# Integer attention in halves on two engines, values evacuated by ScalarE, biases added ahead, and dummy products in TensorE's gaps

## The edit

The changed kernel does the following.

- VectorE takes the row maxima by quarters and subtracts them by halves (1024 elements). ScalarE clamps each half (as a Relu with the bias -30 x0; the exponent constant loses its 30 in return) and scales it. VectorE rounds, forms the polynomial and multiplies by the powers, half by half. The chain of small constants is shorter.
- ScalarE, not VectorE, evacuates the values into `vbd`.
- The rows `bo0`, `bproj` and `bo1` are added to `x` ahead, by `row_to_x`, and `add_to_x` loses its first pass.
- TensorE gets 16, 6, 8, 5 and 10 more dummy products around the four global maxima. The 22 dummies that were there before the transposes wait for the second count of `sc_round`, which is now the first half's subtraction.

```diff
--- before.py
+++ after.py
@@ -47,6 +47,7 @@
 EPS = 1e-5
 RND = 12582912.0
 TWO23 = 8388608.0
+ROUNDED = 5
 QMAX = 127.0
 TINY = 1e-8
 TILES_A = B * H0 // 2
@@ -510,7 +511,7 @@
             pool.memset(bias_c[:, :].bitcast(F32), 0.0)
             pool.memset(expert_rows[:, :, :], 1.0)
             pool.memset(rnd, RND)
-            pool.memset(exponent, (127.0 + N_SHIFT) * TWO23)
+            pool.memset(exponent, 127.0 * TWO23)
             pool.memset(pair_ones[:, :], 1.0)
             pool.memset(signs[:, 0:1], -TWO23)
             pool.memset(signs[:, 1:3], TWO23)
@@ -765,20 +766,37 @@
                                      scale=block8[:, h:h + 1])
             ins.then_inc(sem["kbd_upper"], 1)
 
+            act.wait_ge(sem["zeroed"], 1)
+            act.wait_ge(sem["vbd_psum"], 1)
+            for i in range(2):
+                for j in range(2):
+                    src = bk(5 + i)[j * N:(j + 1) * N, :].rearrange("p (a r d) -> p a r d", a=4, r=PAIRS)
+                    ins = act.activation(vbd[j * N:(j + 1) * N, 4 * i:4 * i + 4, :, j * DH1:(j + 1) * DH1],
+                                         src[:, :, :, j * DH1:(j + 1) * DH1], ACT.Copy)
+            ins.then_inc(sem["vbd_done"], 1)
+
             act.wait_ge(sem["sc_round"], 1)
             for i in range(4):
                 act.activation(ia[:, i * 512:(i + 1) * 512], bk(i), ACT.Identity, bias=rnd,
                                scale=tiny[:, 30:31]).then_inc(sem["scalar_step"], 1)
 
 
-            act.wait_ge(sem["sc_round"], 2)
+            for i in range(2):
+                half = slice(i * 1024, (i + 1) * 1024)
+                act.wait_ge(sem["sc_round"], 2 + i)
+                act.activation(ia[:, half], ia[:, half], ACT.Relu, bias=tiny[:, 55:56]).then_inc(sem["scalar_step"], 1)
+                act.wait_ge(sem["scalar_step"], ROUNDED + 5 + 2 * i)
+                act.activation(ib[:, half], ia[:, half], ACT.Identity, bias=tiny[:, 58:59], scale=tiny[:, 57:58])\
+                    .then_inc(sem["scalar_step"], 1)
+
             for i in range(4):
+                act.wait_ge(sem["sc_round"], 4 + 3 * (i // 2))
                 act.activation(power[i].bitcast(I32), ib[:, i * 512:(i + 1) * 512], ACT.Identity, bias=exponent, scale=-TWO23)\
                     .then_inc(sem["scalar_step"], 1)
-
-            for i in range(4):
-                act.wait_ge(sem["sc_round"], 3 + i)
-                act.activation(ia[:, i * 512:(i + 1) * 512], ia[:, i * 512:(i + 1) * 512], ACT.Relu).then_inc(sem["pb_done"], 1)
+                if i % 2:
+                    for n in (i - 1, i):
+                        act.wait_ge(sem["sc_round"], 5 + n + n // 2)
+                        act.activation(ia[:, n * 512:(n + 1) * 512], ia[:, n * 512:(n + 1) * 512], ACT.Relu).then_inc(sem["pb_done"], 1)
             for i in range(2, 4):
                 act.wait_ge(sem["ptb_psum"], i + 1)
                 act.activation(ptb[:, 1, 4 * (i % 2):4 * (i % 2) + 4, :], bk(4 + i).rearrange("p (a n) -> p a n", a=4), ACT.Copy)\
@@ -1100,9 +1118,15 @@
                 link(v.reciprocal(rinv[:, k:k + 1], rinv[:, k:k + 1]))
                 v.tensor_scalar(prob[:, k % 2, :], prob[:, k % 2, :], rinv[:, k:k + 1], None, ALU.mult).then_inc(sem["p_ready"], 1)
 
-            def add_to_x(t, psum, name):
-                link(v.tensor_tensor(xa[:, t, :], psum, row(name), ALU.add))
-                v.tensor_tensor(x[:, t, :], x[:, t, :], xa[:, t, :], ALU.add).then_inc(sem["x_done"], 1)
+            def row_to_x(name):
+
+                for t in range(T):
+                    ins = v.tensor_tensor(x[:, t, :], x[:, t, :], row(name), ALU.add)
+                steps[0] += 1
+                ins.then_inc(sem["vector_step"], 1)
+
+            def add_to_x(t, psum):
+                v.tensor_tensor(x[:, t, :], x[:, t, :], psum, ALU.add).then_inc(sem["x_done"], 1)
 
             def weight_scales(lo, hi):
 
@@ -1206,10 +1230,14 @@
                     columns_lo(b, f)
                 if k in last:
                     last[k]()
-            v.wait_ge(sem["rows"], 16)
+                if k == TILES_A:
+
+                    v.wait_ge(sem["rows"], 16)
+                    row_to_x("bo0")
+            v.wait_ge(sem["vector_step"], steps[0])
             for t in range(T):
                 v.wait_ge(sem["y0_psum"], t + 1)
-                add_to_x(t, bk(5)[:, 0:256], "bo0")
+                add_to_x(t, bk(5)[:, 0:256])
                 if t == 0:
                     first_stats(1)
             v.wait_ge(sem["x_done"], 2)
@@ -1221,11 +1249,13 @@
 
                 return results.rearrange("p (g n) -> p g n", g=G)[:, :, 2 * N * bp:2 * N * (bp + 1)]
 
-            def global_max(to):
+            def global_max(to, meanwhile=None):
 
                 maxima[0] += 1
                 v.wait_ge(sem["vector_step"], steps[0])
                 v.tensor_scalar(diagonal, ident[:, :], tiny[:, 20:21], None, ALU.mult).then_inc(sem["amax"], 1)
+                if meanwhile:
+                    meanwhile()
                 v.wait_ge(sem["gmax_psum"], maxima[0])
                 link(v.tensor_reduce(to, bk(7)[:, 0:P], X, ALU.max))
 
@@ -1238,7 +1268,7 @@
 
             layer_norm(x, xl, None, started=True)
             link(v.tensor_reduce(c(20), xl[:, :, :], XY, ALU.max, apply_absolute_value=True))
-            global_max(c(22))
+            global_max(c(22), lambda: row_to_x("bproj"))
             scale_of(c(22), c(23), c(24))
             link(v.tensor_scalar(xl[:, :, :], xl[:, :, :], c(24), RND, ALU.mult, ALU.add))
             v.tensor_scalar(xqb, xl[:, :, :], RND, None, ALU.subtract).then_inc(sem["norm_out"], 1)
@@ -1269,15 +1299,6 @@
                                       block8[:, h:h + 1], None, ALU.mult)
             ins.then_inc(sem["kbd_done"], 1)
 
-            v.wait_ge(sem["zeroed"], 1)
-            v.wait_ge(sem["vbd_psum"], 1)
-            for i in range(2):
-                for j in range(2):
-                    src = bk(5 + i)[j * N:(j + 1) * N, :].rearrange("p (a r d) -> p a r d", a=4, r=PAIRS)
-                    ins = v.tensor_copy(vbd[j * N:(j + 1) * N, 4 * i:4 * i + 4, :, j * DH1:(j + 1) * DH1],
-                                        src[:, :, :, j * DH1:(j + 1) * DH1])
-            ins.then_inc(sem["vbd_done"], 1)
-
             link(v.tensor_tensor(c(26), c(25), c(25), ALU.mult))
             link(v.tensor_scalar(c(26), c(26), DH1 ** -0.5, None, ALU.mult))
             for i in range(4):
@@ -1290,43 +1311,46 @@
             scale_of(c(22), c(28), c(29))
             v.tensor_tensor(c(30), c(26), c(29), ALU.mult).then_inc(sem["sc_round"], 1)
 
-            link(v.tensor_tensor(c(31), c(29), c(29), ALU.mult))
+            raw, near, off, small_value, fl = (tiny[:, i:i + 3] for i in (40, 44, 48, 32, 52))
             v.tensor_scalar(c(40), c(29), -LN2, None, ALU.mult)
             v.tensor_scalar(c(41), c(29), INT_B, None, ALU.mult)
-            link(v.tensor_scalar(c(42), c(31), INT_C / INT_A, None, ALU.mult))
-            raw = tiny[:, 40:43]
-            near, off, fl = tiny[:, 44:47], tiny[:, 48:51], tiny[:, 52:55]
+            link(v.scalar_tensor_tensor(c(42), c(29), INT_C / INT_A, c(29), ALU.mult, ALU.mult))
+            v.tensor_tensor(small_value, raw, signs[:, :], ALU.mult)
             link(v.tensor_tensor(near, raw, signs[:, :], ALU.add))
+            v.tensor_scalar(small_value, small_value, TWO23 * TWO23, None, ALU.is_lt)
             link(v.tensor_tensor(near, near, signs[:, :], ALU.subtract))
-            link(v.tensor_tensor(off, near, raw, ALU.subtract))
-            link(v.tensor_tensor(near, raw, signs[:, :], ALU.mult))
-            link(v.tensor_scalar(near, near, TWO23 * TWO23, None, ALU.is_lt))
-            link(v.tensor_tensor(off, off, near, ALU.mult))
-            link(v.tensor_tensor(near, raw, off, ALU.add))
-            link(v.tensor_tensor(off, near, raw, ALU.is_gt))
-            link(v.tensor_tensor(fl, near, off, ALU.subtract))
+            link(v.tensor_tensor(near, near, raw, ALU.subtract))
+
+            link(v.scalar_tensor_tensor(off, near, 0.0, near, ALU.is_gt, ALU.subtract))
+            link(v.tensor_tensor(off, off, small_value, ALU.mult))
+            link(v.tensor_tensor(fl, raw, off, ALU.subtract))
             x0, b_int, c_int = c(52), c(53), c(54)
-            v.tensor_scalar(c(55), x0, float(N_SHIFT), None, ALU.mult)
+            v.tensor_scalar(c(55), x0, -float(N_SHIFT), None, ALU.mult)
             v.tensor_scalar(c(56), x0, -1.0, None, ALU.mult)
             link(v.reciprocal(c(57), x0))
 
             link(v.tensor_scalar(c(58), c(57), -0.5, -0.5, ALU.mult, ALU.add))
-            v.wait_ge(sem["scalar_step"], 6 + BIASES)
-            a3 = ia.rearrange("p (r n) -> p r n", n=N)
-            mrow = rowv[:, 0, :]
-            link(v.tensor_reduce(mrow, a3, X, ALU.max))
-            link(v.tensor_tensor(a3, a3, mrow.unsqueeze(2).broadcast_to([P, 32, N]), ALU.subtract))
-            link(v.tensor_scalar(ia, ia, c(55), None, ALU.max))
```

(38 more changed lines are left out.)

## What the kernel has to compute

```python
# stage "L0 attention": integer attention on x (4 batches x 64 rows x 256), 16 heads of 16
def fake_quant(x):
    s = max(max|x|, 1e-8) / 127            # one scale for the whole tensor
    return clip(round(x / s), -128, 127) * s
qkv = fake_quant(x) @ fake_quant_weight(w_qkv).T + b_qkv
qkv = fake_quant(qkv)
q, k, v = heads(qkv);  q = q * 16 ** -0.5
a_int, s = quant_act_int(q @ k.T)          # integers and one scale
# int_softmax(q=a_int, s):
q = q - jnp.max(q, axis=-1, keepdims=True)
x0_int = jnp.floor(-ln2 / s)
q = jnp.maximum(q, 30 * x0_int)
z = jnp.floor(q / x0_int)
r = q - x0_int * z
b_int = jnp.floor(b / s);  c_int = jnp.floor(c / (a * s * s))
poly = (r + b_int) * r + c_int
exp_int = jnp.maximum(floor(poly * exp2(30 - z)), 0.0)
p = exp_int / jnp.sum(exp_int, axis=-1, keepdims=True)
o = fake_quant(p @ v)
y = fake_quant(o) @ fake_quant_weight(w_proj).T + b_proj
```

## Where the time went without the edit

| | before |
|---|---|
| median of three runs | 509.57 us (507.22 to 509.6) |
| profiled execution, its own time | 506.15 us |
| profiled span | 504.4 us |
| busy share of the span | PE 85%, VectorE 71%, ScalarE 40%, GpSimd 23% |
| chain that ended last | PE 66%, DVE 17%, issue 7%, DMA 4%, ACT 3% |
| first cross attention, output products end | 190.63 us |
| integer attention, to the last addition to `x` | 190.7 to 249.2 us |
| idle time of VectorE before line 1104 (first output) | 5.61 us |

### Profiler output for the unedited kernel

How to read it: one execution, slowest core, us unless ns; L and a number is a source line. 1 busy time by engine, 2 the same in 40 slices (tenths; PEclk the granted TensorE clock), 3 DMA queues, 4 the chain that set the end, 5 groups by cost and what they waited for, 6 DMA issues and landing times.

```text
span 504.4 us, 8478 instructions
## 1 busy us (share of the span) xinstructions
PE 430.5 (85%) x3279; PEld 336.5 (67%) x3279; DVE 358.8 (71%) x893; ACT 200.2 (40%) x399; POOL 117.3 (23%) x118
## 2 busy tenths in 40 slices
PE   5998999999999994208589758999997888899994
PEld 3886888888888892104244436777775554799994
DVE  2886989978776425889731478889886676977772
ACT  1545453526421010125000277666662142366660
POOL 5145098550000000000000286666400100000000
PEclk8999999999999996558799979999999998999998
DMA  7990200000000208990432899784209000039700
GB/s 244 354 253 4 85 0 2 0 1 0 2 1 11 73 0 285 372 344 0 146 122 69 180 266 246 225 231 105 85 1 334 2 1 1 0 106 299 266 1 22
DMA packets 38345, 59.79 MB, mean 119 GB/s; under 512 B 1152, under 2 KB 31376, under 8 KB 38304
## 3 DMA queue, kind: packets, MB, share of 16 engines
q1 hardware_dynamic: 38304, 59.23, 38.6%
HBM read 58.97 MB, written 0.26 MB: 117 GB/s over the span
## 4 chain that ended last, share of the span: by engine, by line
PE 66%; DVE 17%; issue 7%; DMA 4%; ACT 3%; POOL 1%; SPq 1%; POOLq 0%; DVEq 0%; ACTq 0%
PE bank L1779 11%; PE scores L1742 9%; PE scores L2086 5%; PE scores L2269 5%; PE bank L2116 3%; PE bank L2287 3%; PE scores L2101 3%; PE scores L1761 2%; PE bank L2101 2%; PE scores L1634 2%; PE scores L2287 2%; DMA sb_xnt<-in_ctxt 2%; DMA sb_ctx<-in_ctx 2%; PE scores L2018 1%; PE bank L1795 1%
## 5 line engine op out<-in xcount | busy, mean ns | idle before, releaser
L826 ACT ACTIVATE sb_prob<-sb_prob,sb_nmax 128x1024 f32<-128x1024 f32 x32 | 36.8, 1150 | 28.8 <-DVE sb_nmax L1425 28.8
L555 POOL TENSOR_TENSOR sb_rstd<-sb_var,sb_half 128x2 f32<-128x2 f32 (+1 forms) x5 | 3.8, 765 | 178.0 <-DVE sb_var L959 120.7
L1634 PE MATMUL scores<-sb_identb 128*128 128x512 bf16 x101 | 29.1, 453 | 14.7 <-DVE sb_pt L1321 12.8
L1742 PE MATMUL scores<-sb_cols_hi,sb_qs 128*128 128x512 f32 x128 | 39.0, 406 | 1.3 <-ACT sb_prob L711 1.1
L709 ACT ACTIVATE sb_prob<-scores,sb_nmax 128x1024 f32<-128x1024 f32 x16 | 17.8, 1114 | 54.7 <-DVE sb_nmax L1066 54.7
L1423 DVE CUSTOM_DVE_ANT_0 sb_prob<-scores,sb_maskb 128x1024 f32<-128x1024 f32 x32 | 38.8, 1214 | 0.6 <-PE scores L2086 0.6
L620 POOL TENSOR_TENSOR sb_kd<-sb_xnt,sb_kd 64x1024 fp32r<-64x1024 f32 x16 | 37.9, 2376 | 1.9 <-DVE sb_xl L965 0.9
L1634 PEld LDWEIGHTS scores<-sb_identb 128*128 128x128 bf16 x101 | 11.2, 114 | 30.3 <-issue 20.7
L1060 DVE TENSOR_REDUCE sb_mx<-scores 128x1 f32<-128x1024 f32 x16 | 19.6, 1224 | 13.6 <-PE scores L1747 13.5
L1779 PE MATMUL bank<-sb_pt,sb_ctx 128*128 128x256 f32 x128 | 29.0, 379 | 0.0
L2086 PE MATMUL scores<-sb_kd,sb_qd_hi 128*128 128x512 f32 x64 | 24.5, 466 | 4.5 <-DVE sb_qd_lo L1407 4.0
(11 more groups left out here) (512 smaller groups left out, 1176.1 us busy)
## 6 DMA issues: line engine op xcount, KB each, us to landing
sb_xnt<-in_ctxt SPq DMA_DIRECT2D x16, 512.0 KB, 6.8
sb_ctx<-in_ctx SPq DMA_DIRECT2D x6, 1024.0 KB, 11.3
sb_ring<-in_w1b SPq DMA_DIRECT2D x4, 1024.0 KB, 8.1
sb_ring<-in_w2b SPq DMA_DIRECT2D x4, 1024.0 KB, 8.8
sb_wA<-in_w1b SPq DMA_DIRECT2D x4, 1024.0 KB, 5.2
sb_wA<-in_w2b SPq DMA_DIRECT2D x4, 1024.0 KB, 7.9
sb_ring<-in_w2a SPq DMA_DIRECT2D x3, 1024.0 KB, 7.6
sb_ring<-in_w1a SPq DMA_DIRECT2D x2, 1024.0 KB, 7.3
```

The source lines that it names most:

```text
L826: act.activation(smd[:, k % 2, :], smd[:, k % 2, :], ACT.Exp, bias=nmax[:, k:k + 1], scale=1.0 / 16.0, accum_out=sums[:, k, 0:1]).then_inc ...
L1634: mm(bank, identb[:, :], identb[:, :].unsqueeze(1).broadcast_to([P, 4, P]), start=True, stop=True)
L1742: mm(bk(j), qs[k % 2][:, part, c, :], columns[:, c, j * 512:(j + 1) * 512], start=n == 0, stop=n == 3 * KC - 1)
```

## Timing with the edit

Change in run time: -1.4%.

The changed kernel takes 499.95 us (median of 4 runs, 499.08 to 502.56) against 508.39 us for the kernel before beside it: a ratio of 0.9861, 95% interval 0.9826 to 0.9896. The profiled execution took 499.4 us with a span of 497.7.

A forecast was written before the change was run, and what follows sets the result against it. The prediction took a serial chain of global maxima and integer attention, its length set by VectorE, as the bound. It summed 3.2 + 1.5 + 1.1 + 1.2 - 0.5 + 1.8 = 8.3 us, from 509.6 to 501.3 us, range 497.5 to 505.5.

The forecast's parts named there:

- The softmax in halves: Integer softmax, ScalarE's rounding to last product: clamp and scaling to ScalarE, halves overlapped; 19.0 to about 15.9 us, 3.2 less.
- a late last maximum: Gap before the last transposes: clock may fall, ten half-clock dummies delay the last maximum about 1 us; 0.5 taken off.
- Values to ScalarE: Four value copies, 1.72 us, leave VectorE for idle ScalarE; score maxima can start about 1.5 us earlier.
- The clock: Integer attention stretch, granted clock 0.50: dummies should hold it, saving 1.1 us in maxima and about 1.2 in other products.
- The four maxima: Global-maximum products, 0.80 us each: about 0.4 less each at full clock, the first hidden behind the added bias; 1.1 in all.
- transposes, QKV and projection: TensorE's transposes, QKV and projection products: held clock gives about 1.2 us more.
- The prediction's way to no gain: Five dummy sets, half clock, still queued, cost 1 to 2 us each; handovers serialize halves: 511 us; within 0.5% chance 0.05.
- Biases: Bias passes, 0.46 us each with link: one at first output, two at integer projection, one at second attention; 1.8 us.

## Looking back

### Why the prediction was right, and where its steps missed

The forecast was 501.3 us, 8.3 us less than before, mostly from a shorter chain on VectorE. Measured were 499.95 us in the first comparison (8.4 us less, ratio 0.9861) and 498.89 us in a repeat (8.6 us less, ratio 0.9835).

**Main cause.** The main cause is a shorter chain on VectorE. The integer attention is a serial chain on VectorE, and the change takes passes out of it. With every new dummy product taken out the kernel was still 0.9911 of the kernel before (0.9872 to 0.995), 4.5 us, and the stage of the integer attention was 59.15 us against 62.5 to 63.1 in three profiles of the kernel before. The changed kernel has 58.0 and 58.3 us there. The new dummies alone, put into the kernel before, gave a ratio of 0.9938, 3.1 us (1.6 to 4.8), and a stage of 61.6 us. So VectorE's chain has the larger share, and the dummies have a real one, larger in the whole kernel than in the stage.

**The softmax in halves: right mechanism, size off.** The forecast was 3.2 us (the prediction's own figures, 19.0 and 15.9, give 3.1). With the softmax put back whole, the time from rounding to the last product with the powers was 19.02 us; in halves it is 16.64, so 2.4 us. The chain of the two kernels shows why. The first row maximum starts 2.01 us behind ScalarE's first rounding and not 2.89, and clamp and scaling take 2.70 us with them; but the passes that stay on VectorE take 14.63 us in halves and 13.42 whole. This 1.2 us is the part that was sized wrong: the prediction priced ScalarE's halves (at most 1.4 us, measured 1.15 and 1.24) and none of VectorE's. These are its passes over 2048 elements in the kernel with the whole softmax, and then the same pass by halves in the changed kernel (timelines):

```profile
224.61 2.35 DVE L1336 SCALAR_TENSOR_TENSOR sb_arena_o<-sb_pt,sb_tiny,sb_arena_o 128x2048 f32<-128x2048 f32 x1
```

```profile
220.87 1.28 DVE L1348 SCALAR_TENSOR_TENSOR sb_arena_o<-sb_pt,sb_tiny,sb_arena_o 128x1024 f32<-128x1024 f32 x1
```

Twice 1.28 is 2.56 and not 2.35, in each of two such passes. The row maxima by quarters take 2.8 us in the chain against 2.3 whole, the subtraction 2.45 against 2.3. The Trainium skill, "VectorE: DVE Perf Modes", section on the TRN2 errata, says that a fixed cost is paid with every instruction, so that one large tile pays it once. The trace agrees with that: 2.35 against two times 1.28 us.

**What the halves opened behind them: the place was named, the loss was bigger and elsewhere.** The prediction said that the clock might fall in the gap before the last transposes, and took off 0.5 us for a late last maximum. The gap came: TensorE was idle for 3.4 us ahead of the second half's transposes, and the granted clock fell to 0.50. But the ten dummies were done in time, and the last maximum wasn't late. What grew were the transposes and pair sums: the part up to the last reciprocal took 6.47 us, and 6.18 in a repeat, instead of 5.30, 5.84 and 5.30 in three profiles of before. With 12 dummies put into the gap the clock stayed at 1.00 and the part took 5.29 us. So a term of 0.5 us stood for the last maximum, and the loss was 0.9 to 1.2 us in the transposes and pair sums. Some of this part's length varies with the execution: with the whole softmax it was 6.21 us as well, behind old dummies that had run long.

**Values to ScalarE: right.** Forecast 1.5 us, measured 1.2 to 1.5: with the copies back on VectorE the time up to the rounding was 24.24 us instead of 23.13 and 23.09 in the two profiles of the change, and by the parts of the first pair of profiles it is 1.24. With the score products at the full clock in both, the first score reduction came 1.46 us earlier (3.71 against 2.25 us behind the key blocks).

**The clock: right in the maxima, wrong in the QKV products.** The four maxima take 1.26 us less, 1.1 was forecast, and two errors met there: each gave 0.31 us and not 0.4 (0.80 against 0.49), but the first, which was expected to hide behind the added bias, gave as much as the others (1.19 us each where it was 1.50). For transposes, QKV and projection 1.2 was forecast and 0.41 came. The QKV products still took 2.31 us: 16 dummies had kept the clock at 1.00 up to about 197.0, where it fell to 0.50, just ahead of the products at 197.20, although TensorE had run transposes at 196.22. The Trainium skill, "TensorE: Matmul & The Clock Gate", section "What's actually happening", says that the gate goes by how busy the engine has been recently. That agrees with the stretches here: from 200 to 210 us, with 14 dummies, the clock is 0.84 where it was 0.50, and from 227 to 229 us, with TensorE idle, it is 0.66 and falling.

**Queued dummies: given little weight, and true in one place.** The prediction's way to no gain was that dummies run at half clock and are still queued when a real product is wanted. None of the five new sets did that on the chain. An old set did. Ahead of the transposes of `x` behind the integer attention stand 22 dummies that the old kernel has as well. There they ended when the normalised `x` was ready (252.53 and 252.38 us). Since the biases are added ahead, `x` is ready 0.9 us sooner after the projection, while the 22 took 6.6 us instead of 5.9, 3.6 of them at half clock, so the transposes waited for them: the part took 5.19 instead of 3.92 us. This 1.3 us stood in no term of the sum. With 12 instead of 22 the part took 3.92 us, but then the clock was 0.50 from 249 to 252 us, just behind it, and VectorE's next evacuation came 5.65 instead of 3.97 us after the first. So in that execution the queued dummies were the cheaper choice; a count between 12 and 22 was not tried.

**Biases: right in kind, sized a little low.** Forecast 1.8 us; the timelines give 0.46 at the first output, 0.92 at the integer projection and 0.89 at the second cross attention, 2.3 in all. The last is more than forecast, since the pass of the first tile was also in the way of the second. No run takes the biases out alone. The additions ahead cost the chain nothing visible, but the last pair of them was close to it: it ran beside GpSimd's passes and took 3.89 us (1.40 and 2.57), where the pair at 193.83 us took 0.75. The timeline of the changed kernel:

```profile
284.87 2.57 DVE L1124 TENSOR_TENSOR sb_x<-sb_x,sb_rows 128x256 f32<-128x256 f32 x1
```

Of the 4.35 us for which VectorE was idle there in the kernel before, 0.33 were left.

**So the sum hit with terms that missed, and in part by luck.** The terms measured in the profiles are 4.2 us in the stage and 0.9 behind it, 5.1 in all (in the repeat 4.5 to 5.1 and 0.9), where the sum had 8.3. The timed difference is 8.4 to 8.6 us, and the repeated comparison's interval (1.4 to 1.9%, 7.0 to 9.7 us) leaves these 5.1 to 6.0 out. Two to three us thus come from somewhere else.

The traces place part of them behind the stage, in the spectral attention and the last mixture, where no code is changed. There the granted clock fell to 0.50 for a while in some executions: once in two of three profiles of the kernel before (at 422.8 us, under twenty old dummies that took 6.16 instead of 4.48 us, and at 395.7 us), twice in the kernel before with the new dummies, once in seven profiles of the changed kernel and its variants. From VectorE's last addition of the second cross attention to its first of the spectral attention it takes 25.8 us where the clock held, 27.5 and 28.4 us where it fell; from the spectral attention's last addition to the start of the kernel's last one it takes 81.8 to 82.1 us where the clock held, 82.9 to 83.8 where it fell. Busy time of a profile of the kernel before without such a loss, and of the kernel before with the dummies:

```profile
390.00:426.00 36.00, 29.95 (x277) 18.21 (x276) 26.25 (x65) 10.93 (x17) 2.29 (x3) 1.00 0.05 14
```

```profile
390.00:426.00 36.00, 29.96 (x261) 18.98 (x260) 23.48 (x55) 10.71 (x16) 2.29 (x3) 0.91 0.01 3
```

The times point the same way. The three profiled executions of the kernel before took 505.3 to 506.8 us with a mean clock of 0.939, at the fast end of its timed ones; those reach 510.5 us at 0.928, and the changed kernel has 0.952 to 0.966. More such losses in the slower executions may be the rest. That the old kernel loses the clock there more often, and why it would, is not shown. Nor is it shown whether the change makes the stage begin earlier: it begins at 190.7 to 191.4 us in three profiles of before, at 189.8 in both of the change, and at 190.0 to 192.9 in its variants.

### What to carry to other kernels

In a serial chain, price a pass cut in halves by its fixed cost, and look at once for what the other engines do in the gaps that the halves open. Dummy products are queued in order like real ones: whenever the work around them gets shorter, count again how many still fit before the next real product, at the half clock, and look at what the products behind them lose when there are fewer. Where the timed gain is larger than what the profiles place, say so: a sum that hits may have terms that missed.

### What the runs showed of the hardware that was not expected

The time until the clock comes back under steady dummies varies a lot between executions: the same 22 products of 512 columns, each started with the clock at 0.50, took 6.30 to 7.78 us over eleven profiles. The clock also fell soon after real work: in the changed kernel it went to 0.50 at about 227.7 us, 1.3 us behind the last transposes of the first half, after stretches in which TensorE was partly idle. ScalarE took 1.15 us for a Relu over 1024 elements and 1.24 us for a scaled pass, while VectorE took 1.22 to 1.28 us for its own passes of that size with two tensors as operands. With 12 instead of 22 dummies ahead of the transposes of `x` the clock was 0.50 from 249 to 252 us, and four products there took 2.07 instead of 1.13 us. An addition of 128x256 elements on VectorE, 0.42 us elsewhere, took 1.40 and 2.57 us while GpSimd ran passes over 64x1024 elements.
